# Self-attention on eight cores: a new order of transposes, projections, exponentials and copies within a pair of heads

**Profile.** The page is one execution under the profiler, slowest core; times in us unless marked ns, Lnnn a source line. Parts: engine busy times, 40 slices in busy tenths (PEclk is TensorE's granted clock), DMA queues, the critical chain, the costliest instruction groups (busy, mean ns, idle before and its releaser), DMA issues.

```text
span 416.9 us, 7317 instructions; the slowest of 8 cores (412.9 to 416.9 us)
## 1 busy us (share of the span) xinstructions
PE 367.0 (88%) x2560; PEld 298.9 (72%) x2560; DVE 223.7 (54%) x522; ACT 198.3 (48%) x685; POOL 168.5 (40%) x132
## 2 busy tenths in 40 slices
PE   1949998489989999999899999999899997689596
PEld 0837776368879987777578689878676775577396
DVE  3643775346645436776456644234546666366543
ACT  2525665056534435666266444451446663366332
POOL 2136588912454925808212636905124063100100
PEclk9997999869999999999999999999899999699999
DMA  7999699986279898916383287895034020000000
GB/s 222 276 255 264 179 355 302 327 256 187 67 206 280 287 235 203 319 72 200 94 279 124 102 235 201 283 286 186 0 117 136 2 104 0 13 2 0 3 0 27
DMA packets 21207, 69.66 MB, mean 167 GB/s; under 512 B 2866, under 2 KB 4786, under 8 KB 21170
## 3 DMA queue, kind: packets, MB, share of 16 engines
q1 hardware_dynamic: 12322, 41.32, 36.3%
q0 software_dynamic: 7344, 26.74, 19.4%
q10 hardware_dynamic: 1504, 1.13, 1.2%
HBM read 42.18 MB, written 0.26 MB: 102 GB/s over the span
## 4 chain that ended last, share of the span: by engine, by line
PE 63%; DMA 11%; issue 7%; DVE 7%; ACT 6%; POOL 5%; DVEq 0%; SPq 0%; POOLq 0%; ACTq 0%
PE O_ps L323 7%; DMA stage<-w_in 6%; DMA W<-stage 5%; PE A L272 4%; POOL W L1249 4%; PE A L279 4%; PE A L273 4%; PE Q L272 3%; PE Q L279 3%; PE S L494 3%; PE Q L273 3%; PE T L402 3%; DVE prob L1056 2%; PE T L553 2%; ACT S L869 2%
## 5 line engine op out<-in xcount | busy, mean ns | idle before, releaser
L1249 POOL TENSOR_TENSOR W<-stage,W 128x1024 fp32r<-128x1024 f32 x51 | 120.5, 2370 | 34.2 <-DMA W<-stage 33.6
L1238 POOL DMA_DIRECT2D W<-stage x51 | 28.8, 566 | 125.8 <-PE A L279 48.9
L272 PE MATMUL Q<-hTh,W 128*128 128x256 f32 x132 | 40.4, 332 | 12.6 <-POOL W L1249 5.9
L951 DVE TENSOR_TENSOR oTl<-O_ps,oTh 128x256 fp32r<-128x256 f32 x48 | 20.3, 423 | 57.1 <-ACT oTh L707 57.1
L272 PEld LDWEIGHTS Q<-hTh,W 128*128 128x128 f32 x132 | 27.2, 206 | 16.7 <-POOL W L1249 6.1
L869 ACT ACTIVATE S<-S,negmax 128x77 f32<-128x77 f32 x104 | 31.1, 301 | 16.5 <-DVE negmax L1100 13.6
L402 PE MATMUL T<-ident,prob 128*128 128x128 f32 x192 | 31.1, 286 | 5.8 <-DVE prob L1056 4.5
L273 PE MATMUL Q<-hTh,W 128*128 128x256 f32 x132 | 36.0, 299 | 0.0
L707 ACT ACTIVATE oTh<-O_ps 128x256 fp32r<-128x256 f32 x48 | 18.5, 386 | 34.1 <-PE O_ps L323 34.1
L779 ACT ACTIVATE S<-S,negmax 128x256 f32<-128x256 f32 x66 | 29.7, 452 | 9.0 <-DVE negmax L1040 8.7
L402 PEld LDWEIGHTS T<-ident,prob 128*128 128x128 f32 x192 | 20.1, 141 | 19.3 <-DVE prob L1056 11.5
(11 more groups left out here) (201 smaller groups left out, 953.6 us busy)
## 6 DMA issues: line engine op xcount, KB each, us to landing
stage<-w_in SPq DMA_DIRECT2D x54, 512.0 KB, 5.3
W<-stage POOLq DMA_DIRECT2D x51, 512.0 KB, 6.4
W<-w_in SPq DMA_DIRECT2D x20, 384.0 KB, 10.3
W<-w_in SPq DMA_DIRECT2D x8, 512.0 KB, 6.8
bias<-bias_in ACTq DMA_DIRECT2D x7, 128.0 KB, 9.1
bias<-bias_in SPq DMA_DIRECT2D x2, 128.0 KB, 11.7
mln<-mln_in SPq DMA_DIRECT2D x2, 128.0 KB, 11.2
out<-X SPq DMA_DIRECT2D x2, 128.0 KB, 2.0
```

What stands on the lines that cost most here:

```text
L272: nc.tensor.matmul(o, lhs[0], rhs[0], start=(n in starts), stop=False, skip_group_check=True)
L1238: pool.dma_start(high(i), staged(i)).then_inc(high_loaded[n % NSTAGE], 16)
L1249: nc.gpsimd.tensor_tensor(low(i), staged(i), high(i).bitcast(F32), ALU.subtract).then_inc(pool_split, 1)
```

**Timings so far.**

| what | value |
| --- | --- |
| time, median of 3 runs | 425.04 us (421.67 to 427.78) |
| profiled execution, its own time | 418.71 us |
| its span on the slowest core | 416.9 us (eight cores: 412.9 to 416.9) |
| TensorE busy (PE / PEld) | 88% / 72% |
| VectorE, ScalarE, GpSimd busy | 54%, 48%, 40% |
| share of PE in the chain that ended last | 63% |
| stretch 160 to 212 us (second self-attention): PE, DVE, ACT busy | 48.57, 33.14, 29.05 of 52 us |
| stretch 300 to 352 us (third): PE, DVE, ACT busy | 49.87, 31.44, 28.93 of 52 us |
| steady pair of the third block | scores at 326.46, next scores at 331.99 |
| first pair of the third block | second scores at 310.30, weighing at 313.94 |

**Reference program.**

```python
q = (xq @ wq).reshape(B, S, 16, 64)          # B = 8, S = 256
k = (xkv @ wk).reshape(B, T, 16, 64)
v = (xkv @ wv).reshape(B, T, 16, 64)
attn = softmax(einsum('bihd,bjhd->bhij', q, k) * 64 ** -0.5)
out = einsum('bhij,bjhd->bihd', attn, v).reshape(B, S, 1024) @ wo + bo
...
h = layernorm(x);  x = attention(h, h) + x          # self-attention: the stage that is changed
h = layernorm(x);  x = attention(h, ctx_768) + x    # 77 keys
h = layernorm(x);  a, gate = split(h @ w1 + b1);  x = (a * gelu(gate)) @ w2 + b2 + x
```

**Patch.** TensorE: `qk(p+2)` moves ahead of both `turn`s; in the last pair the projection of pair 5 stands between the two `turn`s, and it is left out of the second last pair. ScalarE: the copy of the first head's transpose moves behind the exponentials of the next first head and behind the copy of queries and keys. VectorE: the low half of the output moves from the end of a pair to the next pair, behind the normalisation of its second head, and the copy of the second head's transpose moves behind the normalisation of the next pair's first head.

```diff
@@ pe_self
         for p in range(PAIRS):
             if p + 1 < PAIRS:
                 scores(p + 1)
-            turn(2 * p)
-            turn(2 * p + 1)
             if p + 2 < PAIRS:
                 qk(p + 2)
-            elif p + 2 == PAIRS and g + 1 != EARLY_CONTEXT:
+            turn(2 * p)
+            if p == PAIRS - 1:
+
+                o_project(pe, s, g, r, PAIRS - 3)
+            turn(2 * p + 1)
+            if p + 2 == PAIRS and g + 1 != EARLY_CONTEXT:
 
                 cross_keys(pe, g + 1, 0)
-            if p >= 1:
+            if p >= 1 and p != PAIRS - 2:
                 o_project(pe, s, g, r, p - 1)
             weigh(p)
         o_project(pe, s, g, r, PAIRS - 1)
@@ act_self
         for p in range(PAIRS):
-            pT_copy(2 * p)
             if p + 1 < PAIRS:
                 exps(2 * p + 2)
             if p + 2 < PAIRS:
                 qk_copy(p + 2)
+            pT_copy(2 * p)
             if p + 1 < PAIRS:
                 exps(2 * p + 3)
@@ dve_self
         for p in range(PAIRS):
             normalise(2 * p + 1)
+            if p > 0:
+                dve_o_low(dve, s, r, p - 1)
             if p + 1 < PAIRS:
                 maxima(2 * p + 2)
                 maxima(2 * p + 3)
-            pT_copy(2 * p + 1)
             if p + 1 < PAIRS:
                 normalise(2 * p + 2)
-            dve_o_low(dve, s, r, p)
+            pT_copy(2 * p + 1)
+        dve_o_low(dve, s, r, PAIRS - 1)
```

**Outcome.** Change in run time: +0.72%.

The changed kernel takes 425.74 us (median of 12 runs) where the kernel before takes 422.74 us in the same comparison: a ratio of 1.0072, with an interval of 1.0038 to 1.0105. In a second comparison, of 10 and 19 runs, it took 420.45 us against 419.76 us, a ratio of 1.0017 (0.9983 to 1.0050). The change costs between nothing and 1%. The medians in this document are of all executions, while the ratios leave out the slow ones, in which the cores of one die run longer at a lower clock.

What follows compares the result with a forecast made beforehand. The prediction took a ring of waits through the engines, 5.52 us a pair, as the bound. A block loses about 1.5 us and gains perhaps 0.3; three blocks lose 3.5 us, which gives 428.5; it predicted 428.0 us, range 420.5 to 432.5.

Steps and rivals of the forecast that it cites:

- within 2%: Whole kernel: the case that its time stays within 2% of the kernel before, chance 0.82.
- the 0.33 us at the transposes: Steady pair: TensorE's wait before the second head's transposes, 0.33 us, not won but turned into a wait ahead of the weighing.
- The ring: Steady pair: scores, maximum, exponential, normalisation, copy, weighing and next scores form a chain of waits that sets 5.52 us.
- the one from exponential to normalisation: Steady pair: time from exponential to normalisation in the chain of waits, put at 1.26 us.
- The heads of the blocks: Block start, no projection between: weighing goes from 3.6 us behind its scores to about 4.6 to 4.8; 1.1 us lost.
- The steady pairs: Six steady pairs of each self-attention block: a gain of perhaps 0.3 us in a block.
- The last two pairs: Block end: the moved projection costs about 0.9 us in the second last pair; the last gives 0.4 to 0.5 back.
- The sum: Three self-attention blocks: each loses about 1.5 us and gains perhaps 0.3; together they lose 3.5 us.
- The forecast's strongest way to the other side: Steady pairs: with shorter handovers TensorE's own 5.2 us sets the pair, giving 419.6 us; no chance of its own stated.

**Why the prediction was right, and where its steps were not.**

The forecast was 428.0 us in a range of 420.5 to 432.5, with within 2% as the likeliest; it came from 425.04 us plus 3.5 us, rounded down. That base is the median of 3 runs and lies 2.3 us above the 422.74 of 12 runs, which is the whole distance from 428.0 to the measured time. Measured were 425.74 us against 422.74 us, 3.0 us more, and 0.7 us more in a second comparison (420.45 against 419.76), whose interval (0.9983 to 1.0050) takes in no change at all. That the kernel stays within 2%, and the reason for it, held. That 3.0 comes so near to 3.5 is partly luck: the traces show 1.7 us in two of the three blocks, with terms that missed in both directions, and in the first comparison the changed kernel ran at a lower granted clock (a mean of 0.951 or less on its lowest core in every execution) than in the second (0.954 to 0.959 in nine of ten). How much of the 3.0 us that made is open.

**The main cause, by the runs.** The change puts together two moves on VectorE that work against each other. A steady pair is one of the middle pairs of heads, from the start of its scores to the start of the next. The low half of the output behind the second head's normalisation, alone in the old kernel, takes the steady pair from 5.53 to 5.22 us and the time from 419.76 to 413.28 us. The copy of the second head's transpose behind the next head's normalisation, alone in the old kernel, takes the pair to 5.98 us and the time to 429.77 us. In the changed kernel the late copy eats the gain: its pair takes 5.64 us, and the same kernel with the copy alone put back has 5.41 us and 416.92 us where the changed one has 420.45. The new lists of TensorE and ScalarE give a part back: without them, with both moves on VectorE, the pair takes 5.85 us, a whole block 0.7 us more than in the changed kernel, and the time is 4.9 us above the kernel before (423.85 against 418.95). The forecast said that the 0.33 us at the transposes would turn into a wait ahead of the weighing, and the trace has it there: the weight loads' wait for the normalisation fell from 11.5 to 1.5 us, and a wait of 5.6 us for the copy came up in 20 places.

**The ring (right in mechanism, mis-sized by 0.12 us).** A ring is a chain of waits through the engines that leads back to its start once in every pair. The forecast summed scores, maximum, exponentials, normalisation, copy and weighing to 5.52 us; the pair takes 5.64. The failed term is the one from exponential to normalisation, 1.26 us in the forecast and 1.39 us measured: the normalised head waits 0.17 us for the transposes of the current head to free its tile, and those now stand behind the queries and keys. The other terms came out as 1.19, 0.72, 0.61, 0.73 and 1.01 us, the forecast's own values.

**The heads of the blocks (right).** The forecast lost 1.1 us where the first weighing has no projection ahead of it; the second pair of blocks 2 and 3 went from 4.66 to 5.83 us, 1.17 more.

**The steady pairs (wrong).** They were to gain 0.3 us in a block. Pairs three to seven took 28.10 us before and 28.19 us after in block 2: no gain. The third pair did gain 0.33 us (5.97 to 5.64) and the other four lost 0.11 each. The failed step is the ring's missing 0.12 us above.

**The last two pairs (the term right, their sum of the wrong sign in two blocks of three).** Moving the projection of pair 5 was to cost 0.9 us and give 0.4 to 0.5 back, a loss of about 0.45. The tail, from the start of the last scores to the end of the last projection, went from 11.49 to 10.42 us in block 2, a gain of 1.07, and as much in block 1; in block 3 it went from 10.17 to 10.41, a loss of 0.24. The term itself was about right: with VectorE's new order on the old lists of TensorE and ScalarE the tail takes 10.05 us in both blocks, and the new lists make it 0.37 longer. The failed step is that the forecast put at nothing what VectorE's order does in these pairs: it takes 1.44 us out of the tail of block 2 (11.49 to 10.05) and 0.12 out of that of block 3 (10.17 to 10.05). Of this the late low half, alone in the old kernel, shortens the two tails by 1.69 and 1.25 us, and the late copy, alone, lengthens them by 0.06 and 1.38. What differs between the blocks is the key products of the next stage, which stand in the second last pair in blocks 1 and 2 and are missing in block 3. Where the copy comes early they lengthen the tail: block 2 has 1.32 us more than block 3 in the kernel before, 0.88 with the low half alone made late, and 0.27 in the changed kernel with its copy put back. In the three kernels with the late copy the two tails agree to 0.02 us, so there the key products lie in the wait for the copy and cost nothing.

**The sum.** Over blocks 2 and 3 the trace shows 0.21 and 1.47 us more, 1.7 together, against 1.2 a block forecast. Block 1 gives no sum, since its wait for weights (4.66 to 12.94 us for the second pair before) is larger than anything the order does. The forecast's total was nearer than its parts: the gain in the tails and the missing gain in the steady pairs partly cancel, which is luck.

**The forecast's strongest way to the other side did not happen.** It had TensorE's own work, 5.2 us, as the length of the pair. That number was right: with the low half alone made late the pair takes 5.22 us. But the changed kernel cannot reach it while the copy stands late; with the copy put back and all else as changed the pair is 5.41 us, since the weighing then starts level with the end of the copy (327.89 against 327.97) and takes 1.14 us to the next scores, not 1.01.

The Trainium skill, in "Perfetto Trace Analysis", section "Optimization Strategies", says that when the matmul engine is idle waiting for other engines, those that block the critical path are to be optimised. By that rule the wait for the normalisation was a fair target, and the trace agrees: with the low half alone made late the weight loads wait 7.1 us for it and not 11.5, and the kernel is 6.5 us faster. The same trace shows that the target is a place in an engine's list, not the engine: VectorE was busy for 54% of the span before and after.

**What to carry to other kernels.**

When engines run fixed lists in order, write down every ring that an iteration closes through them, with the durations of the rows, and compare the longest with the busy engine's own work; moving an instruction out of one ring can put it into another. Take a term of a ring from the order that will hold, since a start that is free in the old trace may be a wait in the new one (0.13 us for a tile, 0.35 us for a busy ScalarE here). Try the parts of a change one by one: here one part alone gained 2%, and the whole gained nothing.

**What was not expected of the hardware.**

The granted clock fell in the feed-forward stages of one execution, on six of eight cores, to means of 0.81 to 0.87 over 10 us. On core 1 TensorE was busy for all of both stretches (10.00 of 10 us each) while the clock had 0.91 and then 0.81, and the first feed-forward stage took 28.0 us there. It took 25.8 us on cores 2 and 3, which kept 1.00 and were as busy from 130 to 140 us. A mean of 0.81 lies between TensorE's levels of 1.2 and 2.4 GHz. The next profile of the same kernel had 1.00 in that stretch (130 to 150 us) on all eight cores, and so had the kernel before and the four edited kernels. What brought it on is open.

The Trainium skill, in "TensorE: Matmul & The Clock Gate", section "Seeing it yourself", tells of a peak-current limiter that takes a whole die to 13/16 of 2.4 GHz (81.2%) under dense matmuls on three cores. The 0.81 of this trace is that ratio; that cores 2 and 3 kept 1.00 while cores 0 and 1 of the same die fell does not agree with a whole die, and that six other profiles have 1.00 in the same stretch, with all eight cores at the same work, does not agree with a fall whenever three cores are busy. The measurement decides.
